# Transposes of the probabilities placed between the matmuls of a projection

### What does this kernel compute?

```python
h = jnp.maximum(_layernorm(x, axis=-1), 0.0)
x = x + _L0_gnn_ref(h, adj, ...)     # layer norm with gamma and beta first, then as below
h = jnp.maximum(_layernorm(x, axis=-1), 0.0)
x = x + _L1_gnn_ref(h, adj, ...)
# in each layer
scores = jnp.einsum('bihd,bjhd->bhij', q, k) * SCALE
scores = jnp.where(mask[:, None], scores, MIN_SCORE)
probs = jax.nn.softmax(scores, axis=-1)
out = jnp.einsum('bhij,bjhd->bihd', probs, v)
return out.reshape(bsz, seq_len, INNER) @ w_out.T + b_out
```

### What was edited?

`turn_probs`, which issued the eight transposes in a row, becomes a small class whose `transpose(most)` issues up to `most` of those that are left, with the same waits ahead of each head's first and the same signal on each head's last. Two are issued ahead of the early job, then one behind each matmul of the early projections except the last of each call of `products`, and what is left ahead of `attend`. The `turn1` job takes none.

```diff
--- before.py
+++ after.py
@@ -782,20 +782,29 @@
                                              k[rows, N:2 * N], start=(c == 0), stop=(c == 2))
                 last.then_inc(scores_done, 1)
 
-            def turn_probs(turn, s):
-
-                k = (s - 1) % 2
-                for head in range(2):
-                    pe.wait_ge(probs_written, after(turn, lambda n: 2 * pairs_before(*step_before(n, s)) + head + 1))
-
-                    old = past(turn, lambda n: 2 * pairs_before(*step_before(n, s)) - 2 + head + 1)
-                    if old is not None:
-                        pe.wait_ge(probsT_written, old)
-                    for t in range(T):
-                        for c in range(T):
-                            last = pe.transpose(turned[head][:, c * N + t * P:c * N + (t + 1) * P],
-                                                probs[:, k, head, t, c * P:(c + 1) * P], identity[:, :])
-                    last.then_inc(turned_done, 1)
+            class Turned:
+
+                def __init__(self, turn, s):
+                    self.turn, self.s, self.count = turn, s, 0
+
+                def transpose(self, most):
+
+                    for _ in range(min(most, 4 * T - self.count)):
+                        head, block = divmod(self.count, 2 * T)
+                        t, c = divmod(block, T)
+                        turn, s, k = self.turn, self.s, (self.s - 1) % 2
+                        if block == 0:
+                            pe.wait_ge(probs_written,
+                                       after(turn, lambda n: 2 * pairs_before(*step_before(n, s)) + head + 1))
+
+                            old = past(turn, lambda n: 2 * pairs_before(*step_before(n, s)) - 2 + head + 1)
+                            if old is not None:
+                                pe.wait_ge(probsT_written, old)
+                        made = pe.transpose(turned[head][:, c * N + t * P:c * N + (t + 1) * P],
+                                            probs[:, k, head, t, c * P:(c + 1) * P], identity[:, :])
+                        if block == 2 * T - 1:
+                            made.then_inc(turned_done, 1)
+                        self.count += 1
 
             def attend(turn, s):
 
@@ -823,19 +832,21 @@
                                          probsT[:, k, head, t, :], start=(t == 0), stop=(t == T - 1))
                 last.then_inc(attended_done, 1)
 
-            def products(out_ap, left, right, chunks):
+            def products(out_ap, left, right, chunks, turns=None):
 
                 (left_hi, left_lo), (right_hi, right_lo) = left, right
                 for c in range(chunks):
                     for m, (a, b) in enumerate(((left_hi, right_hi), (left_hi, right_lo), (left_lo, right_hi))):
                         last = pe.matmul(out_ap, a(c), b(c), start=(c == 0 and m == 0),
                                          stop=(c == chunks - 1 and m == 2))
+                        if turns is not None and (c, m) != (chunks - 1, 2):
+                            turns.transpose(1)
                 return last
 
             def parts(hi, lo, f):
                 return (lambda c: f(hi, c)), (lambda c: f(lo, c))
 
-            def job(turn, j):
+            def job(turn, j, turns=None):
                 name, p = j
                 b, g_shift = JOBS[j]
                 if not turn.has(g_shift):
@@ -871,17 +882,17 @@
                     for half in range(2):
                         at = half * INNER0 + p * PAIR
                         last = products(jobs[b][:, half * N:(half + 1) * N],
-                                        parts(w0_hi, w0_lo, lambda a, c: a[:, c, at:at + PAIR]), h, K)
+                                        parts(w0_hi, w0_lo, lambda a, c: a[:, c, at:at + PAIR]), h, K, turns)
                 elif name == "qk1":
                     h = parts(h1T_hi, h1T_lo, lambda a, c: a[:, c, :])
                     for half in range(2):
                         at = half * INNER1 + p * PAIR
                         last = products(jobs[b][:, half * N:(half + 1) * N],
-                                        parts(w1_hi, w1_lo, lambda a, c: a[:, c, at:at + PAIR]), h, K)
+                                        parts(w1_hi, w1_lo, lambda a, c: a[:, c, at:at + PAIR]), h, K, turns)
                 elif name == "v0":
                     last = products(jobs[b][:, 0:INNER0],
                                     parts(h0T_hi, h0T_lo, lambda a, c: a[:, even, c, p * P:(p + 1) * P]),
-                                    parts(w0_hi, w0_lo, lambda a, c: a[:, c, 2 * INNER0:3 * INNER0]), K)
+                                    parts(w0_hi, w0_lo, lambda a, c: a[:, c, 2 * INNER0:3 * INNER0]), K, turns)
                 elif name == "v1":
                     for t in range(T):
                         last = products(jobs[b][:, t * INNER1:(t + 1) * INNER1],
@@ -891,12 +902,12 @@
                     for t in range(T):
                         last = products(jobs[b][:, t * D:(t + 1) * D],
                                         parts(attn0_hi, attn0_lo, lambda a, c: a[:, c, t * P:(t + 1) * P]),
-                                        parts(wo0_hi, wo0_lo, lambda a, c: a[:, c, :]), PAIRS0)
+                                        parts(wo0_hi, wo0_lo, lambda a, c: a[:, c, :]), PAIRS0, turns)
                 elif name == "out1":
                     for t in range(T):
                         last = products(jobs[b][:, t * D:(t + 1) * D],
                                         parts(attn1_hi, attn1_lo, lambda a, c: a[:, c, t * P:(t + 1) * P]),
-                                        parts(wo1_hi, wo1_lo, lambda a, c: a[:, c, :]), PAIRS1)
+                                        parts(wo1_hi, wo1_lo, lambda a, c: a[:, c, :]), PAIRS1, turns)
                 else:
                     h = h0 if name == "turn0" else h1
                     for t in range(T):
@@ -909,11 +920,13 @@
                 for s in range(STEPS):
                     if has_step(turn, s):
                         score(turn, s)
-                    if has_step_before(turn, s):
-                        turn_probs(turn, s)
+                    turns = Turned(turn, s) if has_step_before(turn, s) else None
+                    if turns is not None:
+                        turns.transpose(2)
                     for j in EARLY[s]:
-                        job(turn, j)
-                    if has_step_before(turn, s):
+                        job(turn, j, turns)
+                    if turns is not None:
+                        turns.transpose(4 * T)
                         attend(turn, s)
                     for j in LATE[s]:
                         job(turn, j)
```

### Where does the old version spend its time?

The page is one execution under the profiler, slowest core; times in us unless marked ns, Lnnn a source line. Parts: engine busy times, 40 slices in busy tenths (PEclk is TensorE's granted clock), DMA queues, the critical chain, the costliest instruction groups (busy, mean ns, idle before and its releaser), DMA issues.

```text
span 1260.1 us, 32205 instructions
## 1 busy us (share of the span) xinstructions
PE 1191.6 (95%) x9856; PEld 979.1 (78%) x9856; DVE 918.1 (73%) x3845; ACT 845.8 (67%) x2470; POOL 548.2 (44%) x650
## 2 busy tenths in 40 slices
PE   4899999999999999999999999999999999999986
PEld 3678887887878878787887878878788787888864
DVE  5788776777767788776777777777776787777663
ACT  2677766676767667676676666767676676777773
POOL 1344534444434444344444344444344443444442
PEclk9999999999999999999999999999999999999998
DMA  4001100001000100000011001010001010000000
GB/s 154 22 18 31 31 23 14 29 25 30 23 23 17 30 25 30 22 21 22 25 29 30 21 14 29 25 30 27 24 13 30 25 29 22 24 19 23 18 12 19
DMA packets 45809, 34.00 MB, mean 27 GB/s; under 512 B 19344, under 2 KB 44688, under 8 KB 45712
## 3 DMA queue, kind: packets, MB, share of 16 engines
q1 hardware_dynamic: 27728, 28.32, 7.4%
q10 hardware_dynamic: 17984, 4.72, 1.6%
HBM read 24.64 MB, written 8.39 MB: 26 GB/s over the span
## 4 chain that ended last, share of the span: by engine, by line
PE 82%; issue 6%; POOL 4%; DVE 4%; ACT 3%; DMA 0%; DVEq 0%; POOLq 0%; ACTq 0%
PE jobs L831 42%; PE attended L822 14%; PE scores_even L781 10%; PE turned_even L796 7%; PE turned_odd L796 6%; POOL probs L384 3%; PE jobs L904 2%; ACT probs L462 1%; PE scores_odd L781 1%; DVE stats L613 1%; POOL ln_scale L393 1%; DVE masked L573 1%; ACT attn_hi L481 1%; DVE weights_lo L549 0%; ACT probsT L472 0%
## 5 line engine op out<-in xcount | busy, mean ns | idle before, releaser
L384 POOL TENSOR_TENSOR probs<-probs,inverse 128x512 f32<-128x512 f32 x384 | 399.2, 1040 | 592.4 <-DVE inverse L600 592.4
L462 ACT ACTIVATE probs<-masked,shift 128x256 f32<-128x256 f32 x768 | 381.5, 500 | 101.9 <-DVE shift L583 101.8
L822 PE MATMUL attended<-probsT,values 128*64 128x256 f32 x1536 | 209.5, 394 | 6.7 <-ACT probsT L472 6.7
L472 ACT ACTIVATE probsT<-turned_even 128x512 f32<-128x512 f32 x192 | 114.2, 595 | 138.3 <-PE turned_even L796 138.2
L831 PE MATMUL jobs<-h0T_hi,weights_hi 128*128 128x256 f32 x512 | 156.0, 305 | 7.6 <-DVE weights_lo L549 6.0
L600 DVE RECIPROCAL inverse<-sums 128x2 f32<-128x2 f32 x384 | 62.6, 163 | 134.4 <-ACT probs L462 134.4
L573 DVE CUSTOM_DVE_ANT_0 masked<-scores_odd,mask 128x256 f32<-128x256 f32 x384 | 159.7, 417 | 0.0
L573 DVE CUSTOM_DVE_ANT_0 masked<-scores_even,mask 128x256 f32<-128x256 f32 x384 | 146.7, 419 | 12.3 <-issue 12.3
L822 PEld LDWEIGHTS attended<-probsT,values 128*64 128x64 f32 x1536 | 94.4, 137 | 68.7 <-issue 21.6
L796 PE MATMUL turned_even<-identity,probs 128*128 128x128 f32 x768 | 127.1, 288 | 20.1 <-POOL probs L384 20.1
L462 ACT ACTIVATION_READ_ACCUMULATOR probs<-masked,shift 128x1 f32 x768 | 145.5, 190 | 0.0
(11 more groups left out here) (85 smaller groups left out, 3424.0 us busy)
## 6 DMA issues: line engine op xcount, KB each, us to landing
x_in<-in_x SPq DMA_DIRECT2D x32, 256.0 KB, 2.8
x_again<-in_x SPq DMA_DIRECT2D x32, 256.0 KB, 2.7
out_x<-y SPq DMA_DIRECT2D x32, 256.0 KB, 2.2
adj<-in_adj ACTq DMA_DIRECT2D x64, 64.0 KB, 2.0
weights<-in_w SPq DMA_DIRECT2D x1, 1024.0 KB, 5.9
weights<-in_w SPq DMA_DIRECT2D x1, 768.0 KB, 11.1
weights<-in_w SPq DMA_DIRECT2D x1, 512.0 KB, 8.3
bias_rows<-in_bias ACTq DMA_DIRECT2D x2, 256.0 KB, 7.6
```

Of the source, the lines that this page charges most:

```text
L384: pool.tensor_tensor(pair, pair, inverse[:, s % 2, head, :].unsqueeze(2).to_broadcast([P, T, N]), ALU.mult).then_inc(probs_written, 1)
L462: last = act.activation(probs[:, s % 2, head, t, :], masked[:, s % 2, head, t, :], ACT.Exp, bias=shift[:, s % 2, head, t:t + 1], scale=SCA ...
L472: act.activation(probsT[:, k, head, :, :], turned[head][:, :].rearrange("p (t n) -> p t n", t=T), ACT.Copy).then_inc(probsT_written, 1)
L822: last = pe.matmul(attended[HEAD * head:HEAD * (head + 1), 0:N], v, probsT[:, k, head, t, :], start=(t == 0), stop=(t == T - 1))
```

### What were the times without the change?

| | before |
|---|---|
| time, median of 3 runs | 1265.36 us (1263.73 to 1269.06) |
| span of the profiled execution (its own time is not among the data) | 1260.1 us |
| TensorE matmul busy | 1191.6 us, 95% |
| TensorE weight load busy | 979.1 us, 78% |
| VectorE, ScalarE, GpSimd busy | 918.1, 845.8, 548.2 us |
| share of TensorE in the chain that ended last | 82% |
| transposes of the probabilities, matmul busy | 127.1 us even head, 118.1 us odd head |
| mean granted TensorE clock | 0.991 |

### Did it help?

New time over old: 1.0412, so slower.

The changed kernel takes 1318.18 us (median of 4 runs, 1316.83 to 1318.59), the kernel before 1264.55 us beside it: ratio 1.0412, 95% interval 1.0387 to 1.0437. It is 53.6 us slower. The profiled execution took 1316.83 us, with a span of 1315.1 us.

A forecast was written before the change was run, and what follows sets the result against it. TensorE was taken to bound the kernel. Waits of 4 x 0.16 + 0.7 = 1.35 us per graph, times 32, gave 43 us, cut to 35 for existing waits: 1300 us, range 1260 to 1318.

The forecast's parts named there:

- a transpose costs the same between two matmuls as in a row: On TensorE, transposes 0.110 us apart and matmuls 0.118 us apart are bound by streamed columns, so no TensorE work is removed.
- the rival, a weight load that hides behind a matmul: On TensorE, interleaving hides some 0.05 us on each of 35 transposes: near 1253 us; faster by over 0.5% had chance 0.22.
- the eighth transpose ends seven matmuls later: In a projection of twelve matmuls, the odd head's last transpose ends 7 x 0.118 = 0.82 us later.
- the size of the open wait: `attended` waits for ScalarE's odd-head copy about 0.16 us in steps 0 to 3, about 0.7 us in step 4.
- The deduction of 8 us for waits that exist already: Part of the 43 us summed loss may vanish in existing waits, so 35 us was forecast.
- exponentials up to 0.84 us later would do no harm: ScalarE's exponentials queue behind the later copy, but the next step's transposes mostly have time to spare.
- About a microsecond: Time the next step's transposes mostly have to spare when ScalarE's exponentials come up to 0.84 us later.

### Why was the prediction right in direction and too small in size?

The forecast was 35 us more, 1300 us in a range of 1260 to 1318; measured were 53.6 more and 1318.18, at the upper end of the range.

The main cause: the last transpose of the odd head ends later, and ScalarE's copy of it, which `attended` needs, no longer ends in the shadow of the early projection. TensorE's wait for that copy went from 6.7 to 53.0 us, and an `attended` that has waited takes 1.08 us for its eight matmuls and not 1.01. With all eight transposes put back ahead of the `v0` projection alone, the kernel took 1292.7 us instead of 1318.2, and with the transposes ending only three matmuls later than before (and in a row for `v0`) 1278.6 us, although three of the eight still had matmuls between them.

- That a transpose costs the same between two matmuls as in a row: right. The pair takes 0.22 to 0.23 us, the sum of 0.110 and 0.118. So the rival, a weight load that hides behind a matmul, gave nothing, and the 1253 us that it would have led to did not come.
- That the eighth transpose ends seven matmuls later: right. The estimate had its end 1.85 us behind the last scores; the trace has 1.87 (637.73, and the modelled end at 639.60).
- The step that failed is the size of the open wait: 0.16 us in steps 0 to 3 and 0.7 in step 4 were forecast, 0.25 to 0.29 and 0.86 were measured in the turn without the loop's jump. The term missed is the gap from the copy's end to `attended`: the sum had some 0.05 us for it, and it is 0.14 in every step; the copy's 0.61 us where 0.59 were counted add 0.02. When `attended` does not wait, this gap is hidden and its records even begin 0.07 us before the projection's end (609.21 against 609.28), so the rows of that step could not show it. But the trace before has nine places where `attended` waits for the copy, and they show it: one copy starts at 69.21 and takes 0.61 us, and `attended` starts at 69.95, 0.14 us behind its end. The Trainium skill, in "Perfetto Trace Analysis", section "Summary: the profiler window per engine type", says that a ScalarE record ends with the acknowledged write and hides the semaphore's propagation, and that a TensorE end is an estimate; the 0.14 us of "issue" behind a copy, and the 0.02 us behind a transpose whose end is modelled, agree with it.
- The deduction of 8 us for waits that exist already, from a sum of 43 us to 35, came out in size: five waits with their true sizes are 1.92 us a turn, 61 us in 32 graphs, and the kernel lost 53.6. It was a guess and is made up of several parts. TensorE's wait for the odd probabilities fell from 13.0 to 2.2 us, while a new one for `qk_lo` took 7.9; and the twelve steps behind the loop's jump, which should have grown by some 3 us, took 1.3 less in all (116.4 and 115.1).
- That exponentials up to 0.84 us later would do no harm: right for the changed kernel only, where TensorE is late too and its waits for probabilities fell (33.1 to 22.6 us in all). With the exposed copy removed they do harm: the kernel with a copy 0.35 us later and no exposure lost 11 us. Step 3, 0.26 us longer in the turns without the jump, explains 4.4 us of the 16 by which the profiled executions differ; 5.2 lie in the steps behind the jump, where this kernel has more stretches at the lower clock, and the rest is spread. "About a microsecond" of slack held for the even head (0.8 to 1.9 us before, away from the jump). The odd head had 0.3 to 0.9 us in most steps, and in step 3 0.08 in the turn without the jump (probabilities ready at 572.50, transposes at 572.58) and 0.58 in the other (612.66 and 613.24).

That the copy's exposure, not the alternation, is the cause is shown by a kernel in which the odd head's four transposes stand in a row but behind the seventh matmul: it lost 41 us, and a turn of it without the loop's jump takes 38.44 us, where the change takes 38.47 and the kernel before 36.55. Of the 12 us between the two, about 4 lie in the steps behind the jump, and whether alternation or chance made them is open; so is the rest, which the profiled executions, 5.6 us apart, do not show. Open too is how much of the change's loss comes from the exponentials alone: moving `attended` behind the late job brought the kernel to 1285.7 us, but it makes another copy later, and it saves the 0.19 us that a job behind `attended` costs more.

### What carries over to other kernels?

An instruction block whose result another engine must still carry over ends a chain; place it by when its last instruction ends, not by how evenly it fills the engine. Work it out as last end, plus the consumer's duration, plus the gap that shows only where the waiting engine is really idle (0.14 us here, not 0.05), against the start of the instruction that needs it. Interleaving is safe up to that slack, here 0.53 us (0.67 less 0.14) or four matmuls of 0.118, and only if the next queue behind the copy has slack as well, in every step (the least here was 0.08 us); and it pays only if the mix is cheaper on the engine than the two in a row, which the spacing of ends tells.

### What did the runs show of the hardware that was not expected?

A transpose of f32 data with 128 columns costs 0.110 us in a row, almost as much as a projection's matmul with 256 columns (0.118), and the same inside a mix. Both double together: behind the loop's jump at 541 to 548 us of the changed kernel the mean granted clock was 0.81, so part of that stretch ran at 1.2 GHz and not 2.4, TensorE having waited there, and at 546 us the chain shows 0.21 us for a transpose and 0.21 for a matmul. The Trainium skill, in "TensorE: Matmul & The Clock Gate", section "Back-to-back issue gap", gives about 81 ns for 128 columns and 131 ns for 512 in a sustained stream of weight loads and matmuls, and columns / 2.4 GHz + 2.5 ns for an isolated one at the full clock, an estimate of 0.056 us for 128 columns, 0.109 for 256 and 0.216 for 512. For 256 and 512 columns this trace is near the formula (0.118, and 0.233 from 1.40 us for six), for 128 it is above both figures, and here the measurement decides. Whether the transposes owe this to their data type or to being transposes, no run separates.

A projection behind `attended` takes 1.61 us for 12 matmuls, one behind transposes 1.42. The Trainium skill, in "TensorEngine Tiling (Array Packing)", section "Key Properties", says that a change of tiling mode drains TensorE; the trace agrees with 0.19 us at the change from a 128x64 to a 128x128 array, while changing between transposes and matmuls of one array size costs nothing (0.22 to 0.23 us for a pair, against 0.228).

VectorE's `mask` (128x512, uint8 to bf16) takes 0.42 us with nothing on GpSimd beside it, and up to 1.4 us under GpSimd's addition `residual` of 1.28 us. In the kernel with the copy 0.35 us later, one started at 573.91, took 1.14 us and ended 0.28 us behind the addition (573.49 to 574.77): while the two overlapped it hardly advanced. So a later instruction on GpSimd can make VectorE late, and through it ScalarE.
